# Constant fills of the q and k tiles: twelve GpSimd memsets, or two memsets and ten DMA copies

**Trace summary.** One profiled execution on the slowest core, in us unless ns is written; L12 is line 12 of the kernel. 1 busy time (PEld: TensorE's weight loads), 2 busy tenths in 40 slices (PEclk: granted clock), 3 DMA queues, 4 the chain that ended last, 5 costly groups with the idle time before them and its releaser, 6 DMA issues.

```text
span 275.7 us, 4699 instructions; the slowest of 8 cores (268.2 to 275.7 us)
## 1 busy us (share of the span) xinstructions
PE 219.7 (80%) x1652; PEld 137.5 (50%) x1652; DVE 222.1 (81%) x611; ACT 133.9 (49%) x280; POOL 121.9 (44%) x111
## 2 busy tenths in 40 slices
PE   5548998788998968775574997599999999995790
PEld 1224543344444547464464564256666665872670
DVE  0658999998999887999979987657777478799993
ACT  1026655556575656555464796035344555341230
POOL 3111757475576835565446349700000033762741
PEclk9788999999999989999797799979999999997996
DMA  6970000000000000000000049977000000000011
GB/s 133 281 187 0 4 0 0 2 1 0 2 1 0 1 0 2 0 1 2 0 1 0 4 142 258 205 159 154 4 5 2 4 2 1 2 0 38 21 58 39
DMA packets 6775, 11.84 MB, mean 43 GB/s; under 512 B 1120, under 2 KB 4448, under 8 KB 6624
## 3 DMA queue, kind: packets, MB, share of 16 engines
q1 hardware_dynamic: 6320, 9.51, 14.4%
q10 hardware_dynamic: 432, 2.04, 2.7%
HBM read 7.28 MB, written 4.19 MB: 42 GB/s over the span
## 4 chain that ended last, share of the span: by engine, by line
DVE 35%; PE 32%; DMA 12%; issue 10%; ACT 4%; POOL 3%; SPq 2%; DVEq 1%; POOLq 0%; ACTq 0%
DVE norm_z L152 7%; DMA adj<-in_adj 6%; DVE ffn_xo L1510 4%; DMA k_scratch<-proj_k 3%; DVE gru_rn L495 3%; DVE gru_state L525 3%; DVE gru_kept L520 2%; DVE gru_split L454 2%; PE bankH L1160 2%; PE bankF L1150 2%; DMA k<-k_scratch 2%; PE bankG L1150 2%; DVE norm_stats L117 2%; DVE gru_split L452 1%; SPq L932 1%
## 5 line engine op out<-in xcount | busy, mean ns | idle before, releaser
L141 POOL TENSOR_TENSOR norm_rstd<-norm_vareps,minus_half 128x4 f32<-128x4 f32 x16 | 16.6, 1041 | 34.1 <-DVE norm_vareps L127 34.1
L141 POOL TENSOR_TENSOR ffn_norm_rstd<-ffn_norm_vareps,minus_half 128x4 f32<-128x4 f32 x4 | 4.4, 1103 | 51.4 <-DVE ffn_norm_vareps L127 51.4
L152 DVE TENSOR_SCALAR norm_z<-x_sb,norm_mv,norm_rstd 128x128 f32<-128x128 f32 x48 | 23.8, 703 | 1.7 <-POOL norm_rstd L141 1.7
L117 DVE BATCH_NORM_STATS2 norm_stats<-x_sb 128x6 f32<-128x128 f32 x64 | 13.8, 278 | 8.8 <-DMA x_sb<-in_x 8.7
L542 POOL TENSOR_TENSOR gru_zh<-gru_z,gru_state 128x512 f32<-128x512 f32 x8 | 10.2, 1269 | 14.1 <-ACT gru_z L425 14.1
L1202 DVE TENSOR_REDUCE attn_top<-bankA 128x4 f32<-128x512 f32 x16 | 10.9, 684 | 5.9 <-PE bankA L1100 5.6
L1202 DVE TENSOR_REDUCE attn_top<-bankB 128x4 f32<-128x512 f32 x16 | 11.0, 685 | 5.0 <-PE bankB L1100 4.9
L200 POOL MEMSET q<- 128x2048 f16 x8 | 14.4, 1801 | 0.0
L542 POOL TENSOR_TENSOR gru_zh<-gru_z,gru_first 128x512 f32<-128x512 f32 x4 | 5.1, 1267 | 19.8 <-ACT gru_z L425 19.8
L1510 DVE SCALAR_TENSOR_TENSOR ffn_xo<-ffn_centred,ffn_rstd,ffn_lifted 128x128 f32<-128x128 f32 x16 | 11.5, 775 | 1.2 <-DVE ffn_centred L1497 1.2
L1321 POOL TENSOR_TENSOR ffn_rstd<-ffn_vareps,minus_half 128x4 f32<-128x4 f32 (+1 forms) x5 | 4.5, 906 | 14.1 <-DVE ffn_vareps L1491 14.1
(11 more groups left out here) (340 smaller groups left out, 730.9 us busy)
## 6 DMA issues: line engine op xcount, KB each, us to landing
q_scratch<-proj_q SPq DMA_DIRECT2D x4, 384.0 KB, 3.0
k_scratch<-proj_k SPq DMA_DIRECT2D x4, 384.0 KB, 3.6
q<-q_scratch SPq DMA_DIRECT2D x8, 192.0 KB, 4.6
k<-k_scratch SPq DMA_DIRECT2D x8, 192.0 KB, 4.9
pack<-in_pack ACTq DMA_DIRECT2D x1, 1030.5 KB, 12.1
x_sb<-in_x SPq DMA_DIRECT2D x4, 256.0 KB, 13.5
adj<-in_adj SPq DMA_DIRECT2D x2, 512.0 KB, 16.0
out<-ffn_xo SPq DMA_DIRECT2D x3, 256.0 KB, 2.2
```

What stands on the lines that cost most here:

```text
L117: nc.vector.bn_stats(norm.stats[i % 2][:, g, :], x[:, graph(g)])
L141: nc.gpsimd.tensor_tensor(norm.rstd[s][:], norm.vareps[s][:], w["minus_half"][:], ALU.pow).then_inc(norm.rstd_ready, 1)
L152: inst = nc.vector.tensor_scalar(z[:, graph(g)], x[:, graph(g)], norm.mv[s][:, g, 0:1], norm.rstd[s][:, g:g + 1], ALU.subtract, ALU.mult)
```

**Timings so far.**

| | before |
|---|---|
| median of 3 runs | 277.98 us (277.43 to 278.14) |
| profiled execution, slowest core | 275.7 us (cores 268.2 to 275.7) |
| VectorE busy | 222.1 us, 81% |
| TensorE busy | 219.7 us, 80% |
| GpSimd busy | 121.9 us, 44%, of it 14.4 in the q fills |
| ScalarE busy | 133.9 us, 49% |
| DMA | 11.84 MB; SyncE's queue 9.51 MB |
| chain that ended last | VectorE 35%, TensorE 32%, DMA 12%, issue 10%, ScalarE 4%, GpSimd 3% |

**Computes.**

```python
x = x + gated_graph(relu(layernorm(x)))       # 3 steps of aggregation over adj and a GRU cell
x = x + attention_rows(relu(layernorm(x)))    # additive scores, softmax over rows, elu
x = x + attention_cols(relu(layernorm(x)))    # additive leaky scores, softmax over columns, elu
h = relu(layernorm(x))
x = x + transformer(h)                        # 8 heads of 16, masked softmax(q k), two layernorms, feed forward
```

**Patch.** Two memsets fill the first q tile and the first k tile at the start of GpSimd's program. SyncE, once it has issued the loads of x and adj, copies them by DMA to the other seven q tiles and three k tiles. The fills in the loops go, and the first fetch waits for the copies.

```diff
-    def fill(pool, n):
-        if n < 2 * SETS:
-            pool.memset(q[n // 2][n % 2][:], 0.0).then_inc(queries_ready, 1)
-        else:
-            pool.memset(k[n - 2 * SETS][:], 1.0).then_inc(keys_ready, 1)
+    def fill_first(pool):
+        pool.memset(q[0][0][:], 0.0).then_inc(queries_set, 1)
+        pool.memset(k[0][:], 1.0).then_inc(keys_set, 1)
+
+    def fill_others(sp):
+        sp.wait_ge(queries_set, 1)
+        for n in range(1, 2 * SETS):
+            sp.dma_start(q[n // 2][n % 2][:], q[0][0][:]).then_inc(queries_in, 16)
+        sp.wait_ge(keys_set, 1)
+        for m in range(1, SETS):
+            sp.dma_start(k[m][:], k[0][:]).then_inc(keys_in, 16)
...
                 if c >= len(ORDER) - SETS:
                     mask(c - len(ORDER) + SETS)
-                else:
-                    wt.fill(pool, c)
...
             if p == 0:
-                sp.wait_ge(wt.queries_ready, 2 * SETS)
-                sp.wait_ge(wt.keys_ready, SETS)
+                sp.wait_ge(wt.queries_in, 16 * (2 * SETS - 1))
+                sp.wait_ge(wt.keys_in, 16 * (SETS - 1))
...
             gru.load(sp)
+            wt.fill_others(sp)
...
             wt.constants(pool)
+            wt.fill_first(pool)
...
                 a.slot(slot)
-                if slot >= SETS:
-                    wt.fill(pool, SETS + slot)
```

More of the change, by code:

```diff
@@ L173, in weights @@
     gru_in, pack_in, rows_in = sem("gru_in"), sem("pack_in"), sem("rows_in")
-    ident_ready, keys_ready, queries_ready = sem("ident_ready"), sem("keys_ready"), sem("queries_ready")
+    ident_ready, keys_set, queries_set = sem("ident_ready"), sem("keys_set"), sem("queries_set")
+    keys_in, queries_in = sem("keys_in"), sem("queries_in")
     fold_mm, high, gates_ready, scores_mm, scores_ready, rest_ready = (
@@ L262, in weights @@
     parts = Parts()
-    parts.gate_biases, parts.wake, parts.load, parts.constants, parts.fill = gate_biases, wake, load, constants, fill
+    parts.gate_biases, parts.wake, parts.load, parts.constants, parts.fill_first = gate_biases, wake, load, constants, fill_first
     parts.fold_gates, parts.fold_scores, parts.gate_weights = fold_gates, fold_scores, gate_weights
     parts.folded_gates, parts.score_weights, parts.other_weights = folded_gates, score_weights, other_weights
-    parts.hidden_weights, parts.ident_ready, parts.keys_ready = hidden_weights, ident_ready, keys_ready
-    parts.queries_ready = queries_ready
+    parts.hidden_weights, parts.ident_ready, parts.fill_others = hidden_weights, ident_ready, fill_others
+    parts.keys_in, parts.queries_in = keys_in, queries_in
     parts.gates_ready, parts.scores_ready = gates_ready, scores_ready
```

**Forecast.** The prediction took a latency chain through VectorE's normalisation to bound the second attention, and VectorE to be full in the gated network; 5.4 and 2.8 us made about 8, of which 7 counted: 271.0 us, range 268.5 to 274.5.

**Effect.** Run time went down by 3.1%.

The changed kernel takes 268.75 us (median of 4 runs, 268.12 to 269.6) where the kernel before takes 277.71 (median of 4, 276.61 to 278.14): ratio 0.9693, 95% interval 0.9646 to 0.974. The profiled executions show the same difference: 275.7 us before and 266.9 after, on the slowest core of each. The experiments were timed apart from these, with the kernel before beside them (median 279.32 us); their medians and ratios leave out the runs in a slower state, among them seven of the ten with the k fills back alone, and of these the profiled one.

What follows compares the result with a forecast made beforehand.

Steps and rivals of the forecast that it cites:

- That the overlap costs, and not the fill: Second attention: VectorE's normalisation seems held for as long as GpSimd fills; a fill of 1.81 us ends 0.65 us before its pass.
- The attention, 5.4 us forecast: Second attention: taking the k fills out of the loop shortens the chain through VectorE's normalisation by 5.4 us.
- The four passes: Normalisations in the second attention beside k fills: gains of 1.5, 1.5, 1.6 and, where the overlap is less, an estimated 0.8 us.
- The gated network, 2.8 us forecast: Gated network, where VectorE is the full engine: taking out the q fills gains about 1.0 + 0.9 + 0.9 = 2.8 us.
- The two passes, put at 0.9 each: Gated network: a normalisation of 2.06 us beside a q fill, against 1.15 free, and one more of that kind; 0.9 us each.
- the third term, put at 1.0: Gated network: `gru_kept` takes 1.75 us beside a q fill, where its group's mean is 0.77; a gain of about 1.0 us.
- the other fills of the gated network: Gated network: the remaining q fills fall beside operations that don't slow, so no gain was counted for them.
- The part that other waits take back, 1.2 us of 8.2: Whole kernel: of about 8 us together only 7 are taken, because other waits may take a part back.
- the discount: Whole kernel: the forecast counts 7 us of about 8, in case other waits take a part back.
- The copies, free of charge: SyncE's queue: ten 512 KB copies behind the loads lie outside the chain; DMA engines are empty over 100 us.
- The rival: Early on: 5.2 MB of copies crowd weight loads or instruction fetches, gated network starts late, about 279.5 us; slower given 0.05.

**Why the prediction was right, and which of its steps missed.**

The forecast was 271.0 us in a range of 268.5 to 274.5, and 268.75 came out, near its fast end. The main cause is the one it named. While GpSimd writes a constant fill of 1.8 us, VectorE's normalisation beside it stands still, and that normalisation is a link of the chain that sets the time. A pass (the normalisation of one set of graphs, in four pieces) of the attention by columns took 3.53 us beside a fill and takes 1.98 without it. With only the k fills put back, that pass took 3.54 us again, the additive attention went from 45.88 back to 51.62 us, and the kernel took 0.986 of the old time (0.9788 to 0.9932). With only the q fills put back, the gated network went from 64.92 back to 67.96 us, and the kernel took 0.9812 (0.9757 to 0.9868). The change itself gives 0.9693 (0.9646 to 0.974).

- **That the overlap costs, and not the fill:** this held, and a run isolates it. With three of the k fills left in GpSimd's loop, but started only when VectorE had passed the normalisation, the attention took 45.36 us and the kernel 0.9702 of the old time (0.9648 to 0.9755). The same 1.8 us fills on the same engine then cost nothing that shows. So neither GpSimd's queue nor its busy time was the matter.
- **The attention, 5.4 us forecast:** it measured 5.80 (51.68 to 45.88). The four passes were put at 1.5, 1.5, 0.8 and 1.6 us and lost 1.55, 1.55, 0.82 and 1.75.
- **The gated network, 2.8 us forecast:** it measured 3.02 (67.94 to 64.92), but the sum came so close because its terms missed both ways, which is luck. The two passes, put at 0.9 each, lost 1.04 and 1.23, while the third term, put at 1.0, rested on a misreading. The prediction took the product `gru_kept` to be slowed by the fill beside it, from 0.77 us to 1.75. VectorE's timeline before shows what was really held:

```profile
27.62 2.34 DVE L257 TENSOR_SCALAR pack<-pack 128x128 f32<-128x128 f32 x1
28.25 1.72 DVE L520 TENSOR_TENSOR gru_kept<-gru_keep,gru_n 128x512 f32<-128x512 f32 x1
28.85 1.11 DVE L459 TENSOR_TENSOR gru_agg<-bankB,gru_agg 128x512 f16<-128x512 f32 x1
```

  A scaling of weights, 0.50 us of the chain after the change, waited for the end of the fill (28.09 to 29.89). `gru_kept` and the subtraction behind it stood in the queue: all three end within 0.01 us of one another, 0.07 us after the fill. With the q fills put back alone the scaling took 2.34 us again. Beside another fill, at 73.24 us, `gru_kept` took its usual time:

```profile
73.24 1.80 POOL L200 MEMSET q<- 128x2048 f16 x1
```

```profile
73.40 0.69 DVE gru_kept L520
```

  The chain lost 0.64 us by it, and only on a core whose first gates come late. The time from GpSimd's first step in the gated network (`gru_zh`) to its fourth shows this: on the four cores where the first starts at 22.4 to 23.9 us it was 17.6 us, and is 17.5 to 17.6 on the cores with an early start after the change; on the four that start at 25.9 to 27.4 it was 18.1, and on late cores it is now 17.4.

  That the other fills of the gated network meet nothing they slow is true but for one: a cast beside the fill at 54.70 us took 0.76 us, and takes 0.42 without it.
- **The part that other waits take back, 1.2 us of 8.2:** this step missed. The attention lost 5.80 us where its four passes lost 5.67, so nothing was taken back there. In the gated network a part of one term was: `gru_kept` became 1.06 us shorter, but the link behind it came only 0.64 us sooner. The two stages together lost 8.82 us against 8.2 in the sum. Without the discount the forecast would have been about 269.8 us. That the span of the slowest core lost as much, 8.8, is partly luck: it is another core after the change, and its other stretches cancel. Averaged over the eight cores the stages lost 8.66 us and the spans 7.57 (271.57 to 264.00), because the first gates came 0.72 us later and the stretch between the stages was 0.26 us longer. Whether the change makes the first gates later stays open, as they differ by 5 us from core to core within one execution.
- **The copies, free of charge:** the traces show no cost. They drew about 400 GB/s for two fortieths of the span and were done before 40 us, and the first fetch into these tiles is issued after 150. The rival, that they delay the gated network by several us and bring the kernel to about 279.5 us, did not come about: its first step starts at 23.4 to 27.9 us on the eight cores, and at 22.4 to 27.4 before. Held back to 36 us instead, the copies left the two stages at 64.92 and 45.93 us and the start at 22.9 to 27.9. A cost of some tenths of a per cent is not excluded, as the interval with late copies (0.9669 to 0.9787) overlaps that of the change.

The Trainium skill (SBUF — State Buffer, section "Who interferes with whom") says that VectorE's copies, casts and `tensor_scalar` operations, in the modes that take two port pairs, share one pair with GpSimd as an exclusive lock, so that the later one waits for the whole instruction of the other. The trace agrees: the passes end 0.65 to 0.67 us after the fill beside them (the last after a short fill that follows at once), and so does one that started 0.7 us later with the k fills put back. They wait for its end and are not stretched by some share. Which of the two asked first the rows don't always show, as the row of the held scaling (27.62) starts before that of its fill (28.09). The same section says that an instruction with two SBUF inputs contends only with a GpSimd instruction that reads SBUF, not with one that only writes it. The trace agrees here too, by the 0.69 us of `gru_kept` beside a fill.

**What to carry to other kernels.**

A constant fill on GpSimd is not free just because GpSimd has time for it. Look at what VectorE does in the same microseconds, and at whether that work is in the chain. If one of VectorE's groups shows two durations for the same shape (here 1.98 and 3.53 us for four pieces), set its start times beside GpSimd's timeline. Move the fill to the DMA queues, or start it behind the link that it would hold; here both left the additive attention at its shorter time (45.88 and 45.36 us, against 51.68).

**What the runs showed of the hardware beyond that.**

In these rows, whether VectorE waits goes with the operation and where its input lies, not with how much it moves. Beside a fill of 1.8 us, sums and differences from PSUM (0.68 us), copies from PSUM (0.28), statistics (0.87 for four) and a product of two f32 tiles (0.69) took their usual times, while a scaling of one 128 x 128 f32 tile in SBUF went from 0.60 to 2.34 us. An operation that is queued behind a held one shows a long time of its own (`gru_kept`, 1.72 us, ending with the held one), so the first long row of a run of them is the one to look at.
